# A decoder's state-space stage: decays in PSUM alone, and part of softplus moved to ScalarE and GpSimd

## The chip, the cores and the metric

The kernel runs on one Trainium2 chip, on all 8 cores. Each core takes 8 of the 64 sequences of 128 positions, 128 features wide, and needs nothing from the others. The metric is the device time in microseconds of the slowest core.

## What is computed

Two decoder layers. The first has attention with a bias by distance, cross attention over a context, and a mixture of experts; the second has two state-space (Mamba) layers and a decaying memory, then cross attention and experts. Only the state-space part is touched here. In the reference it reads, for one layer:

```python
xz = x @ in_w.T + in_b
xm, res = jnp.split(xz, 2, axis=-1)
xc = conv1d(xm, conv_w)                       # 4 taps, depthwise, causal
xm = jax.nn.silu(xc + conv_b)
x_dbl = xm @ xp_w.T
delta = jax.nn.softplus(x_dbl[..., :DT_RANK] @ dt_w.T + dt_b)
Bm, Cm = ...                                  # 16 + 16 columns of x_dbl
A = -jnp.exp(A_log)
def step(h, ins):
    d_t, B_t, C_t, u_t = ins
    dA = jnp.exp(d_t[:, :, None] * A)
    h = h * dA + (d_t * u_t)[:, :, None] * B_t[:, None, :]
    y = jnp.einsum('bds,bs->bd', h, C_t)
    return (h, y)
y = (ys + xm * D_ssm) * jax.nn.silu(res)
return y @ out_w.T + out_b
```

There are 256 inner channels and 16 states to each, in fp32. The second layer also sends its output through the memory (`memory_attend`), and a layer norm ends the stage.

## The kernel before

`ssm_phase` does the stage. A core's 8 sequences are taken two at a time (G = 2, so a tile row holds N = 256 positions), through layer one (visits 0 to 3) and then layer two (visits 4 to 7): V = 8 visits, g in the code. The 256 channels are two halves of 128 partitions.

**The loop.** A visit has 16 units (u), each one half of the channels and two of the 16 states (CH = 2), so a unit is 128x512 elements. Two units of the same states make a pair (c = 0 to 7). For a pair,
- ScalarE computes the decays, `decays` (L1777): two Exp of 128x254 elements a unit. They go to a ring in PSUM of three units (`RING`), or, for units 2 and 3 (`SPARE`), to the tile `ss_spare` in SBUF. A decay in the ring waits until the scan three ring units back has ended.
- GpSimd computes the pushes of both units, `push` (L2026), drive times B, 128x1024 elements, at most some three pairs ahead.
- VectorE runs a scan for each unit (`scan`, L1900), then one product with C for both (`weigh`, L1911), which it calls part. Scan and weigh write and read PSUM (`ss_state_ps`).
- TensorE sums part over the states into `ss_y_ps` by matmuls with an identity (`sum_states`, L1592 and L1596). For units in `FOLDED`, every even one, GpSimd first adds the two states of the unit (`fold`, L2038), and one matmul does instead of two. The trace records a matmul in fp32 as two.

**The order.** Each engine has one instruction stream, written out by hand in a function `body` for each engine, with semaphores between them. Beside the pairs of visit g, the same streams prepare visits g + 1 and g + 2 and finish g - 1, at places fixed by c:
- c = 0: ScalarE's two Silu of visit g + 1 with a table load each side (`silus`, L1736 to L1741); VectorE's `gate_y` (L1919) of g - 1.
- c = 1: TensorE `project_bc` (L1569, L1572). c = 2: ScalarE `copy_bc` (L1748, L1749), TensorE `project_delta` (L1579, L1580).
- c = 3: ScalarE `softplus` of g + 1 (L1757 to L1768): Relu and Abs of delta, Exp, Ln, and the square that begins a series for small values; then `scale_x` (L1712) of g + 2.
- c = 4: VectorE `add_out` (L1928), and `log1p` (L1886, L1888, L1891): two products of the series and the maximum of it and the logarithm; TensorE `turn_x`.
- c = 5 to 7: ScalarE `copy_x` (L1717), `copy_u` (L1724), `copy_z` (L1731) of g + 2, each behind a step of TensorE (`turn_x`, `project_u` L1550 to L1553, `project_z` L1561).
- c = 7: GpSimd `deltas` of g + 1 (L1499, L1501), which waits for the maximum.

ScalarE runs `AHEAD` = 2 pairs before: in c it computes the decays of units 2c + 4 and 2c + 5. The rows b_all and c_all come by DMA from DRAM, issued by SyncE (`spread_rows`).

## Time and profile before

| | us |
|---|---|
| timed runs: median of 3 | 782.47 |
| their range | 778.77 to 806.89 |
| the profiled execution: its own time | 778.58 |
| the profiled execution: span of its slowest core (core 6) | 776.8 |
| spans of all cores | 773.4 to 776.8 |
| busy in the span: TensorE, VectorE, ScalarE, GpSimd | 563.9, 576.5, 413.4, 399.3 |
| of this from 282.6 to 576.2 us: TensorE, VectorE, ScalarE, GpSimd | 213.2, 276.3, 179.8, 225.4 |

The time is that of the program, the span that of one core from its first instruction to its last. Busy times count work of an engine only, so an engine that waits for a port inside an instruction is busy by them. Shares over the whole span mix stages with different limits; the last line is for the state-space stage from its first scan to its end.

### The profile page before, as it was taken

What the parts mean: (1) busy time and instruction counts of PE and PEld (TensorE: products, weight loads), DVE (VectorE), ACT (ScalarE), POOL (GpSimd) and SP (SyncE); (2) the same over time, 40 slices, a digit from 0 to 9 for tenths busy, and PEclk for the clock granted to TensorE, in tenths of its full rate; (3) what the DMA queues carried; (4) which work ended last, traced back from release to release, by engine and by line L of the source; (5) the groups of instructions that cost most, each with busy time, mean ns of one, the idle gap of its engine ahead of it and who ended that gap; (6) DMA issues with size and microseconds to landing.
All of it is one profiled execution on the core that took longest, in us unless ns stands there. A gap on an engine that the chain in (4) does not pass through costs nothing. (4 is left out here: it accounts for less than half of the span.)

```text
span 776.8 us, 11304 instructions; the slowest of 8 cores (773.4 to 776.8 us)
## 1 busy us (share of the span) xinstructions
PE 563.9 (73%) x3464; PEld 364.9 (47%) x3464; DVE 576.5 (74%) x1034; ACT 413.4 (53%) x1217; POOL 399.3 (51%) x340
## 2 busy tenths in 40 slices
PE   4687755359893658867787677785766689969895
PEld 1344434235562335544555454554543455545563
DVE  3778845647785069999998989999967556737986
ACT  1588812137463367667575757654313667617552
POOL 4364421214343158888877777868616460403452
PEclk9899955669997668999988979988797675559999
DMA  7750010000000075370625163424000000000000
GB/s 183 193 163 1 2 34 0 0 1 1 2 1 29 2 216 155 64 219 10 208 48 171 17 203 62 157 57 162 0 1 17 1 1 1 1 1 1 1 16 15
DMA packets 20183, 46.98 MB, mean 60 GB/s; under 512 B 6318, under 2 KB 9471, under 8 KB 19354
## 3 DMA queue, kind: packets, MB, share of 16 engines
q1 hardware_dynamic: 20122, 46.25, 20.9%
q8 instruction: 28, 0.46, 0.2%
q14 instruction: 33, 0.27, 0.1%
HBM read 45.46 MB, written 0.79 MB: 60 GB/s over the span
## 5 line engine op out<-in xcount | busy, mean ns | idle before, releaser
L2026 POOL TENSOR_TENSOR ss_push<-ss_b_all,ss_drive 128x1024 f32<-128x1024 f32 x64 | 156.0, 2440 | 25.8 <-DVE ss_drive L1501 25.2
L1777 ACT ACTIVATE ss_decay_ps<-ss_delta,ss_neg_a 128x254 f32<-128x254 f32 x224 | 95.2, 463 | 82.4 <-DVE ss_state_ps L1900 79.4
L1900 DVE TENSOR_TENSOR_SCAN ss_state_ps<-ss_decay_ps,ss_push 128x512 f32<-128x512 f32 x112 | 131.2, 1217 | 8.5 <-POOL ss_push L2026 2.6
L1911 DVE TENSOR_TENSOR ss_part<-ss_state_ps,ss_c_all 128x1024 f32<-128x1024 f32 x64 | 78.3, 1224 | 8.3 <-PE ss_y_ps L1596 6.3
L1596 PE MATMUL ss_y_ps<-ss_part,w_first_ident 128*128 128x256 f32 x256 | 74.3, 418 | 0.0
L2038 POOL TENSOR_TENSOR ss_folded_part<-ss_part 128x256 f32<-128x256 f32 x64 | 47.7, 746 | 49.8 <-DVE ss_part L1911 49.8
L1592 PE MATMUL ss_y_ps<-ss_folded_part,w_first_ident 128*128 128x256 f32 x128 | 46.5, 449 | 27.6 <-POOL ss_folded_part L2038 27.4
L1596 PEld LDWEIGHTS ss_y_ps<-ss_part,w_first_ident 128*128 128x128 f32 x256 | 54.9, 215 | 9.6
L1342 POOL TENSOR_TENSOR em_hid_low<-em_hid,em_hid_high 128x512 f16<-128x512 f32 x24 | 27.7, 1159 | 52.5 <-ACT em_hid_high L1105 51.9
L452 ACT ACTIVATE ca_probs<-ca_scores,ca_neg_max 128x128 f32<-128x128 f32 x128 | 45.7, 402 | 8.4 <-DVE ca_neg_max L518 8.4
L1342 POOL TENSOR_TENSOR gm_hid_low<-gm_hid,gm_hid_high 128x512 f16<-128x512 f32 x24 | 27.8, 1160 | 42.9 <-ACT gm_hid_high L1105 42.4
L525 DVE COPY xa_probsT<-xa_pT 77x512 f32<-77x512 f32 x32 | 21.9, 685 | 30.7 <-PE xa_pT L364 30.7
L452 ACT ACTIVATE xa_probs<-xa_scores,xa_neg_max 128x77 f32<-128x77 f32 x128 | 39.9, 346 | 7.1 <-DVE xa_neg_max L518 6.4
L1592 PEld LDWEIGHTS ss_y_ps<-ss_folded_part,w_first_ident 128*128 128x128 f32 x128 | 23.9, 215 | 39.2 <-POOL ss_folded_part L2038 36.0
L1231 DVE SCALAR_TENSOR_TENSOR em_hid<-em_up_ps,w_moe_d_up_b,em_act_gate 128x512 f32<-128x512 f32 x32 | 23.8, 747 | 20.8 <-ACT em_act_gate L1097 12.2
L364 PE MATMUL xa_pT<-w_first_ident,xa_probs 128*77 128x128 f32 x128 | 31.2, 391 | 7.0 <-ACT xa_probs L452 4.2
L1097 ACT ACTIVATE em_act_gate<-em_gate_ps,w_moe_d_gate_b 128x512 f32<-128x512 f32 x32 | 22.0, 688 | 23.5 <-PE em_gate_ps L975 21.5
L1900 DVE TENSOR_TENSOR_SCAN ss_state_ps<-ss_spare,ss_push 128x512 f32<-128x512 f32 x16 | 32.8, 2095 | 0.1
L525 DVE COPY ca_probsT<-ca_pT 128x512 f32<-128x512 f32 x32 | 22.0, 688 | 14.4 <-PE ca_pT L364 14.3
L1553 PE MATMUL ss_side<-ss_xT,ss_w_tap 128*128 128x256 f32 x96 | 32.0, 480 | 0.0
L364 PEld LDWEIGHTS xa_pT<-w_first_ident,xa_probs 128*77 128x77 f32 x128 | 23.8, 224 | 16.1 <-ACT xa_probs L452 11.8
L452 ACT ACTIVATION_READ_ACCUMULATOR ca_probs<-ca_scores,ca_neg_max 128x1 f32 x128 | 31.0, 242 | 0.0
(416 smaller groups left out, 1597.0 us busy)
## 6 DMA issues: line engine op xcount, KB each, us to landing
ss_b_all<-bc_dram SPq DMA_DIRECT2D x32, 512.0 KB, 9.5
ss_c_all<-bc_dram SPq DMA_DIRECT2D x32, 512.0 KB, 10.7
w_moe_d_gate<-d_gate SPq DMA_DIRECT2D x1, 1024.0 KB
w_moe_d_up<-d_up SPq DMA_DIRECT2D x1, 1024.0 KB
...
```

The lines of the kernel that those rows point to most:

```text
L364: last = nc.tensor.transpose(pT[0:kn, T * hg:T * hg + T], probs[:, n % 2, hg, :], const["ident"][:])
L452: last = nc.scalar.activation(probs[:, u % 2, hg, :], scores[:, n % SCORES, kn * hg:kn * hg + kn], ACT.Exp, bias=neg_max[:, n % SCORES, hg ...
L525: nc.vector.tensor_copy(probsT[:, n % TURNED, :], pT[0:kn, :]).then_inc(copied, 1)
L1342: nc.gpsimd.tensor_tensor(hid_low[:, k % SLOTS, :], hid[:, k % 4, :], hid_high[:, k % SLOTS, :], ALU.subtract).then_inc(hid_low_pool, 1)
L1553: last = nc.tensor.matmul(dst, w_tap[:, i, cols], xT[:, :, i:i + T], start=False, stop=i == TAPS - 1)
L1592: last = nc.tensor.matmul(y_ps[:, h, 0:N], const["ident"][:], folded_part[:, (folds(g, u) - 1) % 2, :], start=False, stop=False)
L1596: last = nc.tensor.matmul(y_ps[:, h, 0:N], const["ident"][:], part[:, u % PARTS, i, :], start=False, stop=u == UNITS - 1 and i == CH - 1)
L1777: last = nc.scalar.activation(seq(decay_at(g, u)[:, i, :]), seq(delta[:, slot, h, :]), ACT.Exp, scale=neg_a[:, h, CH * c + i:CH * c + i + 1])
L1900: nc.vector.tensor_tensor_scan(flat(state_ps[:, n % SLOTS]), flat(decay_at(g, u)), flat(push_all[:, n % PUSHES]), 0.0, ALU.mult, ALU.add). ...
L1911: nc.vector.tensor_tensor(part[:, first:first + 2], state_ps[:], rows, ALU.mult).then_inc(weighted, 1)
L2026: nc.gpsimd.tensor_tensor(push_all[:, first:first + 2], rows, drive[:, slot].unsqueeze(2).to_broadcast([128, 2, CH, N]), ALU.mult).then_in ...
L2038: nc.gpsimd.tensor_tensor(folded_part[:, k % 2, :], part[:, u % PARTS, 0, :], part[:, u % PARTS, 1, :], ALU.add).then_inc(part_folded, 1)
```

## The change

Four things change, all in `ssm_phase`.

- `SPARE` goes. All 16 units have their decays in the ring in PSUM. ScalarE no longer computes by pairs, two ahead, but by units, three ahead: in c those of 2c + 3 and 2c + 4. Each still waits for the scan three units before.
- The series. With e = exp(-|d|), VectorE computed (rising + REST/4) * e, then (ROOT - e) times that, then max(log - LN_ERROR, series). Now ScalarE gives both factors, `falling` = ROOT - e and `rising` = square + REST/4 (the latter by `raise_square`, behind the decays of c = 3), and takes LN_ERROR into the logarithm. GpSimd makes the two products (`products`) behind push 6, and VectorE keeps only the maximum. For visit 0 VectorE makes the products.
- The series no longer lies in the tile conv, but in tiles of its own.
- `FOLDED` is every fourth unit, 0, 4, 8 and 12, not every second.

```diff
-    SPARE = (2, 3)
-    FOLDED, FOLD_BEHIND = tuple(range(0, UNITS, 2)), 6
-    AHEAD = 2
+    FOLDED, FOLD_BEHIND = tuple(range(0, UNITS, 4)), 6
...
+        def products(engine, ops, g, slot):
+
+            engine.wait_ge(falling_ok, g + 1)
+            ops.tensor_tensor(falling[:], falling[:], drive[:, slot], ALU.mult).then_inc(series_ok, 1)
+            engine.wait_ge(rising_ok, g + 1)
+            engine.wait_ge(series_ok, SERIES * g + 1)
+            ops.tensor_tensor(falling[:], falling[:], rising[:], ALU.mult).then_inc(series_ok, 1)
...
-                    nc.scalar.activation(log[:], drive[:, slot], ACT.Ln, bias=1.0).then_inc(log_ok, 1)
-                    act.wait_ge(u_ok, g + 1)
-                    nc.scalar.activation(series[:], drive[:, slot], ACT.Square, scale=0.5, bias=half_shift[:, 0:1]).then_inc(square_ok, 1)
+                    nc.scalar.activation(falling[:], drive[:, slot], ACT.Identity, scale=-1.0, bias=root[:, 0:1]).then_inc(falling_ok, 1)
+                    nc.scalar.activation(rising[:], drive[:, slot], ACT.Square, scale=0.5, bias=half_shift[:, 0:1]).then_inc(square_ok, 1)
+                    nc.scalar.activation(log[:], drive[:, slot], ACT.Ln, scale=1.0 - LN_ERROR, bias=below_one[:, 0:1]).then_inc(log_ok, 1)
+
+                def raise_square(g):
+
+                    act.wait_ge(square_ok, g + 1)
+                    nc.scalar.activation(rising[:], rising[:], ACT.Identity, bias=rest[:, 0:1]).then_inc(rising_ok, 1)
...
-                    after(act, scanned, decay_user(g, u) + 1)
+                    after(act, scanned, n - RING + 1)
...
-                        if c < PAIRS - AHEAD:
-                            terms(g, slot, c + AHEAD)
-                        elif more:
-                            terms(g + 1, 1 - slot, c + AHEAD - PAIRS)
+                        decays_of(g, slot, 2 * c + RING)
+                        decays_of(g, slot, 2 * c + 1 + RING)
                         if g + 2 < V and c == 0:
                             squares(g + 2)
+                        if more and c == 3:
+                            raise_square(g + 1)
...
-                    nc.vector.scalar_tensor_tensor(series[:], series[:], REST / 4, drive[:, slot], ALU.add, ALU.mult).then_inc(series_ok, 1)
-                    dve.wait_ge(series_ok, SERIES * g + 1)
-                    nc.vector.scalar_tensor_tensor(series[:], drive[:, slot], ROOT, series[:], ALU.subtract, ALU.mult, reverse0=True).then_inc(series_ok, 1)
                     dve.wait_ge(series_ok, SERIES * g + 2)
                     dve.wait_ge(log_ok, g + 1)
-                    nc.vector.scalar_tensor_tensor(drive[:, slot], log[:], -LN_ERROR, series[:], ALU.add, ALU.max).then_inc(soft_ok, 1)
+                    nc.vector.tensor_tensor(drive[:, slot], log[:], falling[:], ALU.max).then_inc(soft_ok, 1)
...
+                        if more and c == 6:
+                            products(pool, nc.gpsimd, g + 1, 1 - slot)
```

How ScalarE's stream stands in visit 0 from `copy_bc` (ss_bc_rows) through `softplus` to `scale_x` (ss_xn), before:

```order
L1748 COPY ss_bc_rows<-ss_side 32x256
L1749 COPY ss_rank<-ss_side 64x256
L1777 ACTIVATE ss_decay_ps<-ss_delta,ss_neg_a 128x2x127 x4
L1757 ACTIVATE ss_delta<-ss_side,w_ssm_s_dt_b 128x256 x2
L1760 ACTIVATE ss_drive<-ss_side,w_ssm_s_dt_b 128x256 x2
L1763 ACTIVATE ss_drive<-ss_drive 128x512
L1766 ACTIVATE ss_log<-ss_drive 128x512
L1768 ACTIVATE ss_conv<-ss_drive,ss_half_shift 128x512
L1777 ACTIVATE ss_decay_ps<-ss_delta,ss_neg_a 128x2x127 x4
L1712 ACTIVATE ss_xn<-r_x,ss_mean_sq 128x128 x2
L1777 ACTIVATE ss_decay_ps<-ss_delta,ss_neg_a 128x2x127 x4
```

The same stretch of ScalarE's stream now:

```order
L1738 COPY ss_bc_rows<-ss_side 32x256
L1739 COPY ss_rank<-ss_side 64x256
L1772 ACTIVATE ss_decay_ps<-ss_delta,ss_neg_a 128x2x127 x4
L1747 ACTIVATE ss_delta<-ss_side,w_ssm_s_dt_b 128x256 x2
L1750 ACTIVATE ss_drive<-ss_side,w_ssm_s_dt_b 128x256 x2
L1753 ACTIVATE ss_drive<-ss_drive 128x512
L1756 ACTIVATE ss_falling<-ss_drive,ss_root 128x512
L1757 ACTIVATE ss_rising<-ss_drive,ss_half_shift 128x512
L1758 ACTIVATE ss_log<-ss_drive,ss_below_one 128x512
L1772 ACTIVATE ss_decay_ps<-ss_delta,ss_neg_a 128x2x127 x4
L1763 ACTIVATE ss_rising<-ss_rising,ss_rest 128x512
L1702 ACTIVATE ss_xn<-r_x,ss_mean_sq 128x128 x2
```

The rows look alike, but the decays (x4 is two units) are now those of units 7 and 8 ahead of softplus and 9 and 10 behind it, where they were 8 and 9, then 10 and 11. By the same shift the unit decayed just behind `copy_u` is 15, which was done in the step before. One operation has come into softplus and one behind the decays.

GpSimd's stream in visit 0, from the push of pair 5 to `deltas`, before:

```order
L2026 TENSOR_TENSOR ss_push<-ss_b_all,ss_drive 128x1024
L2038 TENSOR_TENSOR ss_folded_part<-ss_part 128x256
L2026 TENSOR_TENSOR ss_push<-ss_b_all,ss_drive 128x1024
L2038 TENSOR_TENSOR ss_folded_part<-ss_part 128x256
L2026 TENSOR_TENSOR ss_push<-ss_b_all,ss_drive 128x1024
L2038 TENSOR_TENSOR ss_folded_part<-ss_part 128x256
L1499 TENSOR_TENSOR ss_delta<-ss_drive,ss_delta 128x512
```

And now:

```order
L2020 TENSOR_TENSOR ss_push<-ss_b_all,ss_drive 128x1024
L2032 TENSOR_TENSOR ss_folded_part<-ss_part 128x256
L2020 TENSOR_TENSOR ss_push<-ss_b_all,ss_drive 128x1024
L1488 TENSOR_TENSOR ss_falling<-ss_falling,ss_drive 128x512
L1491 TENSOR_TENSOR ss_falling<-ss_falling,ss_rising 128x512
L2020 TENSOR_TENSOR ss_push<-ss_b_all,ss_drive 128x1024
L2032 TENSOR_TENSOR ss_folded_part<-ss_part 128x256
L1481 TENSOR_TENSOR ss_delta<-ss_drive,ss_delta 128x512
```

The fold of unit 6 behind push 6 has gone, and the two products stand there, with push 7 and the fold of unit 8 behind them.

## Rows read from the trace of the kernel before

**Rows 1.** VectorE's timeline, visit 2: start us, us, engine, line, operation, out<-in, count

```profile
357.31 4.61 DVE L1900 TENSOR_TENSOR_SCAN ss_state_ps<-ss_spare,ss_push 128x512 f32<-128x512 f32 x2
...
363.31 2.35 DVE L1900 TENSOR_TENSOR_SCAN ss_state_ps<-ss_decay_ps,ss_push 128x512 f32<-128x512 f32 x2
...
367.05 2.35 DVE L1900 TENSOR_TENSOR_SCAN ss_state_ps<-ss_decay_ps,ss_push 128x512 f32<-128x512 f32 x2
...
374.63 1.10 DVE L1886 SCALAR_TENSOR_TENSOR ss_conv<-ss_conv,ss_drive 128x512 f32<-128x512 f32 x1
```

**Rows 2.** Two lines by source and tile: count, then ns min/median/max

```profile
L1900 DVE TENSOR_TENSOR_SCAN ss_state_ps<-ss_spare,ss_push x16: 1205/1384/3324, 286.3 to 546.6; 128x512 f32<-128x512 f32 x16
...
L146 DVE TENSOR_TENSOR ss_halves<-ss_stats x4: 161/1196/2240, 503.8 to 585.9; 128x2 f32<-128x2 f32 x4
```

**Rows 3.** GpSimd's timeline, visit 2

```profile
357.55 3.27 POOL L2026 TENSOR_TENSOR ss_push<-ss_b_all,ss_drive 128x1024 f32<-128x1024 f32 x1
...
371.41 2.37 POOL L2026 TENSOR_TENSOR ss_push<-ss_b_all,ss_drive 128x1024 f32<-128x1024 f32 x1
374.46 0.73 POOL L2038 TENSOR_TENSOR ss_folded_part<-ss_part 128x256 f32<-128x256 f32 x1 [0.69 <-DVE ss_part L1911]
```

**Rows 4.** VectorE's timeline: the scans of pair 5, visits 0 to 6

```profile
306.89 2.34 DVE L1900 TENSOR_TENSOR_SCAN ss_state_ps<-ss_decay_ps,ss_push 128x512 f32<-128x512 f32 x2
...
341.99 2.34 DVE L1900 TENSOR_TENSOR_SCAN ss_state_ps<-ss_decay_ps,ss_push 128x512 f32<-128x512 f32 x2
...
377.11 2.34 DVE L1900 TENSOR_TENSOR_SCAN ss_state_ps<-ss_decay_ps,ss_push 128x512 f32<-128x512 f32 x2
...
412.84 2.34 DVE L1900 TENSOR_TENSOR_SCAN ss_state_ps<-ss_decay_ps,ss_push 128x512 f32<-128x512 f32 x2
...
449.79 2.34 DVE L1900 TENSOR_TENSOR_SCAN ss_state_ps<-ss_decay_ps,ss_push 128x512 f32<-128x512 f32 x2
...
487.69 2.34 DVE L1900 TENSOR_TENSOR_SCAN ss_state_ps<-ss_decay_ps,ss_push 128x512 f32<-128x512 f32 x2
...
526.33 2.34 DVE L1900 TENSOR_TENSOR_SCAN ss_state_ps<-ss_decay_ps,ss_push 128x512 f32<-128x512 f32 x2
```

**Rows 5.** Waits of VectorE in the stage: us in total, times, longest

```profile
DVE ss_part L1911 <- PE ss_y_ps L1596: 6.3, 5, 2.2
```

**Rows 6.** VectorE's timeline: pair 1, decays in SBUF, visits 0 and 6

```profile
286.32 5.10 DVE L1900 TENSOR_TENSOR_SCAN ss_state_ps<-ss_spare,ss_push 128x512 f32<-128x512 f32 x2
...
507.23 2.34 DVE L1900 TENSOR_TENSOR_SCAN ss_state_ps<-ss_spare,ss_push 128x512 f32<-128x512 f32 x2
```

**Rows 7.** ScalarE's timeline: silus of visit 0, then softplus of visit 2

```profile
289.52 1.28 ACT L1741 ACT_TABLE_LOAD   x1
...
365.44 0.36 ACT L1748 COPY ss_bc_rows<-ss_side 32x256 f32<-32x256 f32 x1
...
368.37 0.87 ACT L1777 ACTIVATE ss_decay_ps<-ss_delta,ss_neg_a 128x254 f32<-128x254 f32 x2 [1.54 <-DVE ss_state_ps L1900]
369.18 0.82 ACT L1757 ACTIVATE ss_delta<-ss_side,w_ssm_s_dt_b 128x256 f32<-128x256 f32 x2
...
372.02 0.70 ACT L1768 ACTIVATE ss_conv<-ss_drive,ss_half_shift 128x512 f32<-128x512 f32 x1
372.63 1.65 ACT L1777 ACTIVATE ss_decay_ps<-ss_delta,ss_neg_a 128x254 f32<-128x254 f32 x4
```

**Rows 8.** TensorE's timeline: the end of project_bc, visits 2 and 6

```profile
361.12 1.05 PE L1572 MATMUL ss_side<-ss_u_in,w_ssm_s_xp_bc 128*32 128x256 f32 x4
...
514.18 1.05 PE L1572 MATMUL ss_side<-ss_u_in,w_ssm_s_xp_bc 128*32 128x256 f32 x4
```

**Rows 9.** Windows: length, busy by engine; last three PEclk, DMA share, GB/s

```profile
357.40:362.20 4.80, 4.73 (x19) 2.73 (x19) 4.77 (x3) 3.67 (x11) 3.42 (x2) 1.00 0.00 0
507.40:515.20 7.80, 7.80 (x20) 4.42 (x20) 7.47 (x7) 0.87 (x2) 4.22 (x5) 0.58 0.00 0
452.40:460.40 8.00, 7.97 (x21) 5.80 (x22) 6.91 (x6) 1.61 (x4) 7.87 (x6) 0.57 0.81 326
```

More of the change, by code:

```diff
@@ L1472, in ssm_phase, with decay_at @@
         folds = lambda g, u: len(FOLDED) * g + sum(1 for f in FOLDED if f <= u)
[L1474 to L1493 removed]
+        def decay_at(n):
+            return decay_ps[:, n % RING]
         def deltas(engine, ops, g, slot):
@@ L1865, in _ @@
                 softplus(0, 0)
+                raise_square(0)
                 copy_x(1)
@@ L1869, in _ @@
                 copy_u(1)
-                for c in range(1, AHEAD):
-                    terms(0, 0, c)
+                decays(0, 0, 2)
                 copy_z(1, 1)
@@ L1993, in _ @@
                 dve.wait_ge(gam, 8)
+                products(dve, nc.vector, 0, 0)
                 log1p(0, 0)
@@ L2075, in _ @@
                 nc.gpsimd.memset(xT[:], 0.0).then_inc(zeroed, 1)
[L2076 to L2078 removed]
                 nc.gpsimd.memset(outT[:], 0.0).then_inc(zeroed, 1)
[L2080 removed]
+                for tile, value in ((half_shift, SHIFT / 2), (root, ROOT), (rest, REST / 4), (below_one, 1.0 - LN_ERROR)):
+                    nc.gpsimd.memset(tile[:], value).then_inc(half_ok, 1)
                 inverse_rms(0)
```

41 lines of the change are left out of this document (13 added, 28 removed).

## The prediction

> **What bounds the kernel now.** The page comes first: the span is 776.8 us on the slowest core, and the program's own profiled time 778.58 us, so 1.8 us lie outside the span. My sum is made against 778.6; the three timed runs have a median of 782.5, 0.5% above it, and a move within 2% either way (763 to 794 us) is about what a measurement of this kernel cannot tell from no change. The edits touch only the state-space stage, some 294 us from 282.6 to 576.2 us. Next comes VectorE's timeline of one visit [rows 1]: scan pair, weighing, scan pair, with no idle time. A pair with decays in PSUM repeats every 3.74 us (363.31 to 367.05). So VectorE sets the pace, and a microsecond taken from it or made idle on it counts in full. Two things there are longer than their work.
>
> First, the pair on decays in SBUF (units 2 and 3): 6.00 us from 357.31 to 363.31, 2.26 more than another pair. Scans of `ss_spare` last from 1205 to 3324 ns, and a product of 128x2 elements with both inputs in SBUF lasts 161 or 2240 ns [rows 2]. GpSimd's push of 357.55 took 3.27 us, that of 371.41 took 2.37 [rows 3]. So a VectorE instruction with two SBUF inputs and a GpSimd push do not run side by side: one waits until the other has ended. Scans that take decays from PSUM, beside the same pushes, last their 1.17 us.
>
> Second, the softplus series: three instructions from 374.63 to 377.11, 2.48 us [rows 1, 4]. The first took 1.10 us, beside the fold of 374.46 [rows 3].
>
> The start of pair 5 in each visit is my clock [rows 4]: 35.10 us from visit 0 to 1, then 35.12, 35.73, 36.95, 37.90, 38.64. The excess from visit 3 on has VectorE waiting for TensorE's sums, 6.3 us in five waits [rows 5], and in visit 6 the work of the memory.
>
> **The change, part by part.** I count in each visit from F, the end of scan 5 (here 363.31 + 2.35 = 365.66).
>
> *Decays in SBUF gone.* In visits 1 to 5 each spare pair costs 2.26 us too much; in visit 6, and so in 7, no push meets it and it costs nothing (2.34 us for both scans) [rows 6]. That is 11.3 us, and 21.4 us remain from the start of pair 5 to the next F (377.11 - 341.99 - 11.45 - 2.26). In visit 0 the pair takes 5.10 us for two scans, 2.8 too long [rows 6]. But there the SBUF decays also gave cover: ScalarE's table loads end at 290.80 [rows 7], and with the ring decay 3 comes only behind them, where pair 1 starts at 286.3. The 2.8 us come back as a wait, and about 1.3 more, as two of ScalarE's new operations are ahead of copy_x there.
>
> *Three VectorE operations become one.* Alone that is 2.48 us less one maximum of about 0.6: 1.9 us a visit, 13 us in seven visits. This is the part that I expect to go nowhere, for the factors arrive late and the maximum meets a push:
> - Relu starts when decay 8 is out, 0.15 + 0.81 us after F, if TensorE has delivered. Today decay 9 is what it follows (368.37), and softplus lasts 3.45 us to the next decays (369.18 to 372.63) [rows 7]. One more 128x512 operation adds 0.6 (the rows have 0.70 for one, with overlap 0.55 to 0.7). Two decays, 1.65, and the new addition of the constant, 0.6, follow. The second factor is ready at F + 7.2.
> - GpSimd has done push 6 by F + 4.4 (today push 7 behind it starts at 371.41, F + 5.7 [rows 3]), and a little later the first product. The second, priced between 0.69 us, VectorE's time for this shape, and 2.37 us, a push of twice the elements, goes in at 1.26, near half a push. It ends at F + 8.5.
> - Push 7 is queued right behind it and waits for nothing: F + 8.5 to 10.85. VectorE reaches the maximum at F + 9.0 (374.63). Both its inputs are in SBUF, so it waits for the push and ends at 11.5. Pair 5 starts at F + 11.6, where today it is 11.45. The gain is zero. If the products are late, push 7 still starts ahead of VectorE, since no semaphore lies between the two on GpSimd.
>
> This waits on a lock, by the trace. The Trainium skill says so too ("SBUF — State Buffer", Who interferes with whom): an operation of VectorE with two SBUF inputs contends with a GpSimd instruction that reads SBUF, and the first to start keeps the port for the whole instruction. By that rule the saving of 1.9 us is spent here; were it untrue for the maximum, the sum would be rival 2.
>
> *TensorE's delivery now shows.* Relu needs the projection of delta, behind project_bc. From the start of pair 1 to its end is 4.86 us in visit 2 (357.31 to 362.17) and about 8 in visit 6 (514.18 + 1.05, from 507.23) [rows 8]; visits 4 and 5 are like 2, visits 1 and 3 take 6.5. The granted clock was 1.00 in the first case (the 2.4 GHz level) and 0.58 in the other (mostly at 1.2 GHz) [rows 9]. F now comes 6.1 us behind the start of pair 1, so project_bc ends at F - 1.2, + 0.45 or + 1.95. Behind it are two copies, 0.36 us for the first and 0.65 for both [rows 7], and two decays. Relu starts 2.3 us after project_bc: 0, 1.7 or 3.2 us later than assumed above. L, from F to pair 5, is then 11.6, 13.3 or 14.8 us. Today log1p has 1.9 us of slack (square done at F + 7.1, used at 9.0), and this slack is gone.
>
> *Unit 15's decay moves behind copy_u.* The chain is: maximum ended, fold 8 0.75, sums of 8 and 9 1.55, project_u P, copies 0.75, decay 15 0.8. That decay is wanted 8.65 us after pair 5's start, so VectorE stands for P - 4.75 us. P is 4.6 us at full clock (visits 0, 1, 5), 6.4 in visit 2, 7.6 in visit 3 and 7.9 in visit 4 (452.4 to 460.4, granted clock 0.57) [rows 9]. The stalls would be 0, 1.65, 2.9 and 3.2, where today the same slow stretches cost 0.66, 1.87 and 2.16, part of the 6.3 of rows 5.
>
> *Fewer folds.* GpSimd drops 32 folds of 0.73 us, 23 us, and adds 14 products, 18 us. It has idle time in both, so this is worth nothing. TensorE gets one matmul more for each of 32 units, about 0.45 us each at full clock, 1.8 a visit, between waits; a share of it could reach the end only at low clock. Bounds: 0 to +6 us; I take 0.
>
> *Start and end.* The first series has the products on VectorE: one more ScalarE operation and the late addition, less one wait, +0.3 us, counted in visit 0. The last visit keeps its end.
>
> *Sum*, by interval to pair 5, new against now: visit 1: 21.4 + 13.3 = 34.7 against 35.1, -0.4. Visit 2: 33.0, -2.1. Visit 3: 34.7 + 1.65 = 36.35, +0.6. Visit 4: 33.0 + 2.9 = 35.9, -1.05. Visit 5: 33.0 + 3.2 = 36.2, -1.7. Visit 6 (its other work as today, 25.6, and 14.8): 40.4, +1.8. Visit 7: 0. Visit 0: +1.3, and its series, L of about 12.5 for 11.7, +1.1, together +2.4. All: -0.5 us. **778.6 - 0.5 = 778 us.** Large savings are given back by waits that the change makes.
>
> **Rivals.**
> 1. *Full clock throughout.* If TensorE's clock stays at 1.00 in these stretches, every L is 11.6 and no stall is left: -2.1, -2.1, -2.7, -3.9, -4.9, -1.4 and 0 in visit 0, 17 us, **761 us**. For: shorter visits and more matmuls. Against: half the stretches have a slow part today, and TensorE still waits ahead of each. Partly so, it lands between.
> 2. *No collision at the maximum* and factors in time: 11.3 + 13 = 24 us, **754 us**. For: the edit's plain arithmetic. Against: the two durations of rows 2, the long push of rows 3, and the queue order on GpSimd.
> 3. *The maximum gets in ahead of push 7* when both are ready. L shrinks by 1.9, but decay 15 comes only 0.65 sooner, so 1.0 to 1.2 is lost again there: about 1 us in seven visits, **771 us**. Against: the push starts without a signal, VectorE needs about 0.1 us for one.
> 4. *Slower.* Place: relu behind project_bc, and decay 15 behind project_u. Price: up to 3.2 us each and visit, if TensorE falls to 1.2 GHz there. With every stretch slow an interval is 21.4 + 14.8 + 3.2 = 39.4 us, some 22 us more in all, **801 us**; with half of the now-full ones slow, **789 us**. It decides from the point where L and the stall together pass 13.7 us a visit, which is what 35.1 leaves.
>
> **How the numbers follow.** The walk with today's mix of clocks, 771 to 787 us with rival 3 in it: 0.50 and 0.10. Rival 1, mostly so (760 to 769): 0.16. Rival 2: 0.06. Rival 4 (788 and over): 0.18. The range leaves out rival 2 and the far ends of 1 and 4: 766 to 790 us. Under 763: rival 2 and the lower third of rival 1, 0.12. Over 794: a good third of rival 4, 0.07. Within 2%: 0.81.
>
> **What would show it.** Right: scans all near 1.2 us and none of 3.3; the maximum lasting 2 to 2.5 us in most visits, ending where push 7 ends, though its shape takes 0.7; GpSimd waiting for `ss_rising` ahead of the second product; ScalarE waiting for project_u with decay 15 behind it, and VectorE idle ahead of scan 15 where the clock is low; intervals of 33 to 36 us. Wrong: a maximum of 0.7 us, or VectorE idle for the series semaphore instead of a long maximum; intervals of 31 us (rival 2); or a long idle time at another place, as ahead of scan 3 in each visit, where I count 1 us of slack.

## The result, and the profile after

The changed kernel takes **793.6 us** (median; 792.4 to 813.9), the kernel before on the same chip 781.4 us: ratio **1.0154**, 95% interval 1.0116 to 1.0193. It is slower, by 12 us or 1.5%: less than the 2% that the prediction took for the limit of what can be told, but the interval does not hold 1. The prediction was 778.0 us with a range of 766 to 790. In some executions of any of these kernels the cores of one die show a lower granted clock and take some per cent longer, as in that of 813.9 us; the ratios leave these out.

The profiled execution took 793.34 us, its span is 791.5 us on core 7 (before: 778.58 and 776.8 us, core 6). VectorE's timeline of visit 2, from pair 2 on, and at the end scan 14 and 15:

```profile
370.63 2.35 DVE L1893 TENSOR_TENSOR_SCAN ss_state_ps<-ss_decay_ps,ss_push 128x512 f32<-128x512 f32 x2
...
378.10 1.23 DVE L1893 TENSOR_TENSOR_SCAN ss_state_ps<-ss_decay_ps,ss_push 128x512 f32<-128x512 f32 x1
381.39 1.23 DVE L1893 TENSOR_TENSOR_SCAN ss_state_ps<-ss_decay_ps,ss_push 128x512 f32<-128x512 f32 x1 [2.06 <-ACT ss_decay_ps L1772]
382.66 1.22 DVE L1904 TENSOR_TENSOR ss_part<-ss_state_ps,ss_c_all 128x1024 f32<-128x1024 f32 x1
383.80 0.41 DVE L1921 TENSOR_TENSOR r_x<-ss_out_ps,r_x 128x256 f32<-128x256 f32 x1
384.19 2.81 DVE L1884 TENSOR_TENSOR ss_drive<-ss_log,ss_falling 128x512 f32<-128x512 f32 x1
386.93 2.33 DVE L1893 TENSOR_TENSOR_SCAN ss_state_ps<-ss_decay_ps,ss_push 128x512 f32<-128x512 f32 x2
...
394.39 1.23 DVE L1893 TENSOR_TENSOR_SCAN ss_state_ps<-ss_decay_ps,ss_push 128x512 f32<-128x512 f32 x1
397.47 1.23 DVE L1893 TENSOR_TENSOR_SCAN ss_state_ps<-ss_decay_ps,ss_push 128x512 f32<-128x512 f32 x1 [1.85 <-ACT ss_decay_ps L1772]
```

Against [rows 1, 4] three things are to be seen. No scan is long any more. VectorE, which had no idle time in this stretch, stands 2.06 us ahead of scan 9 and 1.85 us ahead of scan 15. And the one maximum lasts 2.81 us, longer than the three operations of before together (2.48 us). From F, the end of scan 5 (370.63 + 2.35 = 372.98), to pair 5 it is 13.95 us, where it was 11.45.

GpSimd's timeline of the same stretch:

```profile
375.00 2.35 POOL L2020 TENSOR_TENSOR ss_push<-ss_b_all,ss_drive 128x1024 f32<-128x1024 f32 x1
379.45 1.27 POOL L1488 TENSOR_TENSOR ss_falling<-ss_falling,ss_drive 128x512 f32<-128x512 f32 x1 [2.11 <-ACT ss_falling L1756]
382.88 1.27 POOL L1491 TENSOR_TENSOR ss_falling<-ss_falling,ss_rising 128x512 f32<-128x512 f32 x1 [2.15 <-ACT ss_rising L1763]
384.11 2.35 POOL L2020 TENSOR_TENSOR ss_push<-ss_b_all,ss_drive 128x1024 f32<-128x1024 f32 x1
386.41 1.17 POOL L2032 TENSOR_TENSOR ss_folded_part<-ss_part 128x256 f32<-128x256 f32 x1
```

Push 7 (384.11 to 386.46) starts 0.08 us ahead of the maximum (384.19), which ends 0.5 us after it: a wait of 2.1 us and 0.69 of work. GpSimd itself stands idle for 2.1 us ahead of each product, since the factors come late. ScalarE shows why:

```profile
373.31 0.36 ACT L1738 COPY ss_bc_rows<-ss_side 32x256 f32<-32x256 f32 x1 [2.38 <-issue]
...
373.85 1.66 ACT L1772 ACTIVATE ss_decay_ps<-ss_delta,ss_neg_a 128x254 f32<-128x254 f32 x4
376.33 0.84 ACT L1747 ACTIVATE ss_delta<-ss_side,w_ssm_s_dt_b 128x256 f32<-128x256 f32 x2 [0.83 <-PE ss_side L1570]
...
380.51 1.65 ACT L1772 ACTIVATE ss_decay_ps<-ss_delta,ss_neg_a 128x254 f32<-128x254 f32 x4
382.10 0.70 ACT L1763 ACTIVATE ss_rising<-ss_rising,ss_rest 128x512 f32<-128x512 f32 x1
...
395.84 0.84 ACT L1714 ACTIVATE ss_conv<-ss_side,ss_u_bias 128x256 f32<-128x256 f32 x2 [5.62 <-PE ss_side L1543]
```

TensorE's timeline beside it: the end of project_bc, the sums of units 2 and 3, project_delta.

```profile
372.18 1.05 PE L1562 MATMUL ss_side<-ss_u_in,w_ssm_s_xp_bc 128*32 128x256 f32 x4
373.16 1.99 PE L1586 MATMUL ss_y_ps<-ss_part,w_first_ident 128*128 128x256 f32 x8
375.09 0.70 PE L1569 MATMUL ss_side<-ss_rank,w_ssm_s_dt 64*128 64x256 f32 x2
375.62 0.59 PE L1570 MATMUL ss_side<-ss_rank,w_ssm_s_dt 64*128 64x256 f32 x2
```

For copy_bc the profile names no releaser, but it starts 0.08 us behind the end of project_bc (372.18 + 1.05 = 373.23). Relu waits for project_delta, which stands behind the sums. It starts at 376.33, F + 3.35; decays 9 and 10 stand behind all of softplus (380.51), and the last addition, which product 2 needs, behind them (382.10). copy_u waits 5.62 us for project_u, and decay 15 stands behind it.

TensorE's granted clock, in windows from the row of zeros to the end of project_bc, visits 2 to 4 (length, busy by engine, PEclk, DMA share, GB/s), answers to [rows 9]:

```profile
366.90:373.30 6.40, 6.40 (x20) 3.66 (x21) 6.14 (x6) 4.03 (x13) 5.64 (x5) 0.73 0.00 0
404.40:410.80 6.40, 6.40 (x20) 3.70 (x21) 6.14 (x6) 4.01 (x14) 5.63 (x5) 0.73 0.00 0
441.90:448.30 6.40, 6.40 (x20) 3.68 (x21) 6.14 (x6) 4.03 (x13) 5.64 (x5) 0.73 0.00 0
```

Visits 1 and 5 have the same 6.4 us and 0.73. Before, this stretch took 6.4 us in visits 1 and 3 and 4.8 or 4.7 us at 1.00 in visits 2, 4 and 5. The waits of VectorE in the stage, where the 6.3 us of [rows 5] are gone:

```profile
DVE ss_state_ps L1893 <- ACT ss_decay_ps L1772: 28.4, 14, 4.7
```

In the changed kernel pair 5 starts at 312.14, 349.49, 386.93, 424.40, 461.92, 499.46 and 540.99: intervals of 37.35, 37.44, 37.47, 37.52, 37.54 and 41.53 us, where [rows 4] give 35.10 to 38.64. These six hold 9.4 of the 14.7 us by which the span grew. The rest: 2.5 from the first maximum to pair 5 of visit 0, 1.1 in the next interval, 3.3 in the end of the stage, from the last gate_y to the last write of r_x (there the granted clock was 0.57 from 591.4 to 606.8, before 0.91 from 575.6 to 587.7; this part lies behind the 576.2 us to which the busy times of before are given), 2.8 ahead of the first maximum, -4.3 behind the stage. The 2.8 us are within what traces scatter: the first maximum started at 277.9 us before, and at 279.8 and 281.7 in two kernels below that leave this part as it was. All this compares one core with one core. The eight cores run the same program, and they do not agree:

| us | six intervals | end of the stage | behind it |
|---|---|---|---|
| before, cores 0, 2, 5, 6 | 219.4 to 219.5 | 12.1 | 187.2 to 189.5 |
| before, cores 1, 3, 4, 7 | 216.1 to 216.2 | 14.9 | 184.6 to 187.5 |
| changed, all eight | 226.7 to 229.5 | 15.4 to 15.5 | 184.7 to 185.1 |

So the visits are slower on every core, by 7 us at the least. The last two columns go against each other: in the kernel with push 7 first, below, six cores have 12.1 and 189.0 to 189.1, and two have 13.2 and 184.8. The 3.3 us at the end and the -4.3 us behind it are best taken together; why they go together was not followed up.

### The profile page after: what moved, and what is told of

It reads as the page before. It is cut to its first block and busy times, and to the rows that moved or that the text cites. A ratio compares the mean times of both kernels' runs of the same rounds, so it can differ in the third digit from the quotient of the medians.

```text
span 791.5 us, 11397 instructions; the slowest of 8 cores (786.3 to 791.5 us)
## 1 busy us (share of the span) xinstructions
PE 581.6 (73%) x3528; PEld 382.4 (48%) x3528; DVE 568.0 (72%) x1020; ACT 425.3 (54%) x1233; POOL 390.8 (49%) x323
## 5 line engine op out<-in xcount | busy, mean ns | idle before, releaser
L1893 DVE TENSOR_TENSOR_SCAN ss_state_ps<-ss_decay_ps,ss_push 128x512 f32<-128x512 f32 x128 | 152.1, 1220 | 37.0 <-ACT ss_decay_ps L1772 28.4
L2020 POOL TENSOR_TENSOR ss_push<-ss_b_all,ss_drive 128x1024 f32<-128x1024 f32 x64 | 149.8, 2349 | 34.6 <-DVE ss_drive L1483 25.5
L1772 ACT ACTIVATE ss_decay_ps<-ss_delta,ss_neg_a 128x254 f32<-128x254 f32 x256 | 107.4, 463 | 45.8 <-DVE ss_state_ps L1893 43.7
L1586 PE MATMUL ss_y_ps<-ss_part,w_first_ident 128*128 128x256 f32 x384 | 108.8, 429 | 4.0 <-DVE ss_part L1904 4.0
L1586 PEld LDWEIGHTS ss_y_ps<-ss_part,w_first_ident 128*128 128x128 f32 x384 | 81.9, 217 | 23.8 <-DVE ss_part L1904 7.3
L2032 POOL TENSOR_TENSOR ss_folded_part<-ss_part 128x256 f32<-128x256 f32 x32 | 26.3, 821 | 41.1 <-DVE ss_part L1904 41.1
L1582 PE MATMUL ss_y_ps<-ss_folded_part,w_first_ident 128*128 128x256 f32 x64 | 25.0, 479 | 28.8 <-POOL ss_folded_part L2032 28.8
L1714 ACT ACTIVATE ss_conv<-ss_side,ss_u_bias 128x256 f32<-128x256 f32 x16 | 6.7, 470 | 46.4 <-PE ss_side L1543 46.4
L364 PE MATMUL ca_pT<-w_first_ident,ca_probs 128*128 128x128 f32 x128 | 23.2, 311 | 9.9 <-ACT ca_probs L452 6.2
L1229 DVE TENSOR_TENSOR gm_hid<-gm_up_ps,gm_act_gate 128x512 f32<-128x512 f32 x32 | 21.8, 685 | 11.2 <-PE gm_up_ps L975 8.3
```

Of the source, the lines that this page charges most:

```text
L364: last = nc.tensor.transpose(pT[0:kn, T * hg:T * hg + T], probs[:, n % 2, hg, :], const["ident"][:])
L1582: last = nc.tensor.matmul(y_ps[:, h, 0:N], const["ident"][:], folded_part[:, (folds(g, u) - 1) % 2, :], start=False, stop=False)
L1586: last = nc.tensor.matmul(y_ps[:, h, 0:N], const["ident"][:], part[:, u % PARTS, i, :], start=False, stop=u == UNITS - 1 and i == CH - 1)
L1772: last = nc.scalar.activation(seq(decay_at(n)[:, i, :]), seq(delta[:, slot, h, :]), ACT.Exp, scale=neg_a[:, h, CH * c + i:CH * c + i + 1])
L1893: nc.vector.tensor_tensor_scan(flat(state_ps[:, n % SLOTS]), flat(decay_at(n)), flat(push_all[:, n % PUSHES]), 0.0, ALU.mult, ALU.add).the ...
L2020: nc.gpsimd.tensor_tensor(push_all[:, first:first + 2], rows, drive[:, slot].unsqueeze(2).to_broadcast([128, 2, CH, N]), ALU.mult).then_in ...
```

## The experiments

Ratios are to the kernel before on the same chip, in brackets the 95% interval. The groups of runs were made on different chips, so where a run is compared with the changed kernel, it is by the two ratios, and the difference is uncertain by some 3 to 4 us. "Interval" is from pair 5 to pair 5 in visits 1 to 5, L from F to pair 5. Where project_bc is said to take 4.7 or 6.4 us, the stretch from the row of zeros to its end is meant.

### One part of the change at a time, on the kernel before

**No decays in SBUF** (ScalarE by pairs as before, series and folds as before).

```diff
-    SPARE = (2, 3)
+    SPARE = ()
```

> Only the decays in SBUF are taken out; ScalarE keeps its order by pairs, two ahead, the series stays on VectorE and every second unit is folded. My theory (the new order of ScalarE's stream and the late factors cost the time, not the ring): scans all near 1.2 us, no wait ahead of scan 9 or of scan 15, the step from pair 5 to pair 5 falls from about 35.1 to about 32.9 us in visits 1 to 5, and the kernel is some 11 us faster than before (0.986). Rival (three PSUM slots are too few, the SBUF decays gave the cover): VectorE waits 2 us or more for a decay in each visit, and it is 0.995 or slower.

769.6 us, **0.9856** [0.9818, 0.9894]: -11 us, as the theory had it. Intervals are 33.4 to 34.6 us. Visit 0 pays one wait of 1.83 us at scan 4 for the cover that is gone.

**The same, with ScalarE by units.**

```diff
-                            terms(g, slot, c + AHEAD)
...
+                        decays_of(g, slot, 2 * c + RING)
+                        decays_of(g, slot, 2 * c + 1 + RING)
```

> As the first one, but ScalarE goes by units, three ahead, as in the changed kernel; the series stays on VectorE and the folds stay. My theory: decay 9 now stands behind softplus, and softplus waits for TensorE, so VectorE waits ahead of scan 9 by about 1.3 us (not 2.06, as softplus is one operation shorter), and 0 to 1.5 ahead of scan 15; with the wait ahead of scan 3 in visit 0 this gives back most of the 11 us: 0.994 to 1.002 of before. Rival (the order is harmless and the longer softplus alone makes scan 9 late): no wait there, as fast as the first one.

771.2 us, **0.9880** [0.9834, 0.9925]. I had expected 0.994 or more. The order by units brings 10.9 us of waits for decays in eight places, but takes away the waits for TensorE's sums (5.2 us in six places with pairs). It costs some 1.5 us by the medians.

**The series alone** (factors by ScalarE, two products on GpSimd, one maximum).

> Only the series is moved: two factors by ScalarE, two products by GpSimd, the maximum on VectorE; the decays in SBUF, ScalarE's order by pairs and the folds are those of before. My theory: relu stands about 3.5 us behind the end of scan 5, the second factor is ready some 6.5 us later, product 2 and push 7 follow, so the maximum lasts 2 us or more or is waited for and pair 5 starts at 14 us instead of 11.5: 2.5 to 2.8 us in seven visits, some 18 us slower (1.023). Rival (VectorE has two operations less, the move pays): 5 to 12 us faster.

796.8 us, **1.0198** [1.0152, 1.0244], as the theory had it: L is 14.1 us in visits 1 to 5. This is not a matter of TensorE: project_bc takes 4.7 us in each of them, as at full clock. In this order relu follows decay 9, which waits for scan 6, and starts at F + 3.5 however early TensorE is. VectorE's timeline, visit 1:

```profile
349.92 2.81 DVE L1905 TENSOR_TENSOR ss_drive<-ss_log,ss_falling 128x512 f32<-128x512 f32 x1 [2.29 <-POOL ss_falling L1511]
```

It waits for product 2, and starts when that has ended; by then push 7 has started too (349.84 to 352.18), and the maximum waits for it. The part of the change that was to take 1.9 us a visit from VectorE costs 15 us in all when it is the only change.

**Fewer folds alone.**

```diff
-    FOLDED, FOLD_BEHIND = tuple(range(0, UNITS, 2)), 6
+    FOLDED, FOLD_BEHIND = tuple(range(0, UNITS, 4)), 6
```

> Only the folds: one unit in four instead of one in two. My theory: this is worth little, GpSimd was not the limit and TensorE's extra matmuls fall into its waits: 0.996 to 1.005. Rival (TensorE is the hidden limit, its 1.8 us more a visit all count): 10 to 14 us slower, with the waits of the weighing for TensorE well above the 6.3 us of before.

790.2 us, **1.0118** [1.0075, 1.0162]. My theory falls; the rival's 10 to 14 us is about right (9 measured), and so is its sign, longer waits for TensorE: 11.9 us for 6.3. VectorE's waits for sums, then the windows of TensorE's project_u, visits 2 and 3 (columns as above):

```profile
DVE ss_part L1911 <- PE ss_y_ps L1596: 11.9, 6, 2.5
```

```profile
385.50:393.30 7.80, 7.79 (x21) 5.68 (x22) 6.89 (x6) 1.58 (x4) 7.67 (x5) 0.57 0.61 210
423.10:430.90 7.80, 7.80 (x21) 5.69 (x22) 6.85 (x6) 1.55 (x4) 7.67 (x5) 0.58 0.68 253
```

project_u takes 7.8 us in visits 1 to 4, with a granted clock near 0.57; before it took 7.6 and 7.9 us in visits 3 and 4, and 4.7 or 6.4 in the others. The wait for the sums that stand behind it is then 2.5 us in each.

**Two of these folds at a time.** Left out are those of units 2 and 6, then those of 10 and 14.

> The kernel before with the folds of units 2 and 6 alone left out (two of the four that the change drops). Theory A: the loss of fewer folds (9 us alone) comes from units 10 and 14, whose sums stand just ahead of project_z and of the sum that closes a visit, with project_bc behind it: no change here, 780 to 783 us, ratio 0.998 to 1.003. Theory B: every fold counts alike through TensorE's extra matmul and its granted clock: half of the loss, 1.005 to 1.007.

> The kernel before with the folds of units 10 and 14 alone left out. Theory A: all or nearly all of the loss of the four, ratio 1.009 to 1.013, with VectorE's waits for TensorE ahead of weighings up from 6.3 us to about 11. Theory B: half of it, 1.005 to 1.007.

784.8 us, **1.0038** [1.0006, 1.0070], and 783.9 us, **1.0030** [0.9995, 1.0065]. Each half costs 2 to 3 us by its ratio, so theory A, which gave 1.009 to 1.013 to the late two, falls. Both ratios lie under those of theory B; whether the halves together cost less than the four (0.7% for 1.2%) the intervals leave open. The traces of the slowest cores do part them: from pair 5 of visit 0 to that of visit 6 the early two cost 0.4 us, the late two 3.4 us, all four 5.4 us. Without units 2 and 6 project_u takes what it took before (4.7, 4.7, 6.4, 7.6, 7.9 us in visits 0 to 4). Without 10 and 14 it takes 4.7, 6.3, 7.8, 7.8, 7.8 us, with intervals of 37.5 us in visits 3 and 4. Within this last run, with one program, the six intervals take 222.8 to 222.9 us on two cores and 216.5 to 218.1 on the other six. As far as these traces show, the cost is not so much a matmul as the share of visits in which the slow clock falls on a step that is waited for.

### Undoing one thing in the changed kernel

**All folds back.**

> The changed kernel with every second unit folded again. The folds alone cost 9 us on the kernel before, by waits of the weighing for TensorE, at project_bc and project_u below full clock in nearly each visit. If TensorE's load and clock delay relu in the changed kernel too (my theory), this gains 5 to 10 us on it (1.002 to 1.009 of before) and project_bc is short (4.7 us from gate_y instead of 6.4) in most visits. If the changed kernel is slow by ScalarE's longer stream alone (rival), project_bc may go as it likes, and it stays at 1.013 to 1.017.

789.3 us, **1.0115** [1.0091, 1.0139], 3 us less than the changed kernel, which is within the noise of the two ratios. The number lies between the theory's and the rival's, and project_bc is short (4.7 us) in one visit of five, not in most. There L is 12.1 us, in the other four 13.7. Waits for decays are still 25.9 us.

**Decay 9 ahead of softplus.**

```diff
                             if c == 3:
+                                decays_of(g, slot, 9)
                                 softplus(g + 1, 1 - slot)
...
-                        decays_of(g, slot, 2 * c + RING)
+                        if c != 3 or not more:
+                            decays_of(g, slot, 2 * c + RING)
```

> The changed kernel with the decay of unit 9 ahead of softplus instead of behind it. Its wait of 2.06 us ahead of scan 9 in each visit goes. Theory A (the chain relu, factors, product 2, push 7, maximum sets pair 5, and the wait ahead of scan 9 stood in front of a wait for that chain): relu is not earlier, only one decay less lies between softplus and the second factor, so 0.8 us a visit is gained, some 5 us: 1.008 of before, and the maximum waits longer for its semaphore. Theory B (the wait ahead of scan 9 is the cost): all 2.06 us of six visits and the 2.5 of visit 6 are gained, 14 us: 0.997.

796.9 us, **1.0225** [1.0189, 1.0261]: neither theory. Visit 2, ScalarE and then VectorE:

```profile
378.27 0.87 ACT L1772 ACTIVATE ss_decay_ps<-ss_delta,ss_neg_a 128x254 f32<-128x254 f32 x2 [1.75 <-DVE ss_state_ps L1895]
379.09 0.82 ACT L1747 ACTIVATE ss_delta<-ss_side,w_ssm_s_dt_b 128x256 f32<-128x256 f32 x2
```

```profile
386.14 2.82 DVE L1886 TENSOR_TENSOR ss_drive<-ss_log,ss_falling 128x512 f32<-128x512 f32 x1 [1.52 <-POOL ss_falling L1491]
388.88 2.33 DVE L1895 TENSOR_TENSOR_SCAN ss_state_ps<-ss_decay_ps,ss_push 128x512 f32<-128x512 f32 x2
```

The wait ahead of scan 9 is gone, and a wait of 1.5 us for product 2 stands in its place. L is 13.3 us, 0.6 less than in the changed kernel, but the wait ahead of scan 15 is 2.4 to 2.7 us, some 0.7 more, and the interval is 37.6 us as in that kernel. So the 2 us ahead of scan 9 lay beside the chain relu, factors, product 2, push 7, maximum. That chain sets L; the wait was under its cover. And relu again starts at F + 3.5, behind decay 9, though project_bc takes 4.7 us in all five visits: full clock there is of no use to this order. Why the kernel is slower than the changed one is not in these visits; the two traces differ by 1.7 us up to pair 5 of visit 0, 1.1 in the six intervals and 6.4 behind the last gate_y.

**project_delta ahead of the sums of units 2 and 3.**

> The changed kernel with TensorE's project_delta ahead of the sums of units 2 and 3 instead of behind them. Relu waits for it 0.83 us in each visit. If that wait is on the chain to the maximum (theory), pair 5 starts 0.8 us earlier in each visit: 5 us gained, 1.009 of before. If ScalarE's own decays are what is late (rival), nothing: 1.015.

788.9 us, **1.0105** [1.0081, 1.0129], 4 us less than the changed kernel, near the 5 us of the theory. Relu starts 2.2 to 2.3 us behind project_bc, where it takes 3.1 in the changed kernel; the wait ahead of scan 9 is 0.74 us or nothing, and the intervals are 35.6 to 36.7 us. Project_bc is at full clock in visits 2 and 4, and L is 11.5 us there and 13.0 in the others. On all eight cores the six intervals gain 6 to 11 us; part of it is lost behind them (254.5 us from pair 5 of visit 6 to the end of the traced core, for 250.5).

**Push 7 ahead of the products.**

```diff
-                        push_and_fold(g, slot, c)
-                        if more and c == 6:
+                        push(g, slot, c)
+                        if more and c == 7:
                             products(pool, nc.gpsimd, g + 1, 1 - slot)
+                        fold_behind(g, c)
```

> The changed kernel with GpSimd's two products behind push 7 instead of ahead of it (fold 8 behind them). If the maximum waits for push 7 on a port that both engines need, it now meets only fold 8 (0.73 us): its duration falls from 2.8 to some 1.4 us, pair 5 starts 1.4 us earlier, fold 8 and project_u about 2.5 us earlier, so the wait ahead of scan 15 goes as well: 2.5 to 3 us in most visits, 15 to 20 us, 0.992 to 0.996 of before. Rival (the maximum is slow of itself, or waits for something else of GpSimd's): it stays at 2.8 us and little is gained.

773.5 us, **0.9908** [0.9889, 0.9927], 19 us less than the changed kernel by the ratios, from an exchange of two rows on GpSimd. Visit 2, GpSimd and then VectorE:

```profile
369.65 4.67 POOL L2020 TENSOR_TENSOR ss_push<-ss_b_all,ss_drive 128x1024 f32<-128x1024 f32 x2
374.29 1.26 POOL L1488 TENSOR_TENSOR ss_falling<-ss_falling,ss_drive 128x512 f32<-128x512 f32 x1
377.59 1.27 POOL L1491 TENSOR_TENSOR ss_falling<-ss_falling,ss_rising 128x512 f32<-128x512 f32 x1 [2.04 <-ACT ss_rising L1763]
378.82 0.72 POOL L2032 TENSOR_TENSOR ss_folded_part<-ss_part 128x256 f32<-128x256 f32 x1
```

```profile
376.10 1.23 DVE L1893 TENSOR_TENSOR_SCAN ss_state_ps<-ss_decay_ps,ss_push 128x512 f32<-128x512 f32 x1 [2.11 <-ACT ss_decay_ps L1772]
...
378.89 1.20 DVE L1884 TENSOR_TENSOR ss_drive<-ss_log,ss_falling 128x512 f32<-128x512 f32 x1
380.02 2.33 DVE L1893 TENSOR_TENSOR_SCAN ss_state_ps<-ss_decay_ps,ss_push 128x512 f32<-128x512 f32 x2
```

Push 7 now fills the time in which GpSimd waited for the factors. The maximum meets only fold 8, and lasts 1.20 us. L is 12.4 us (13.94), the wait ahead of scan 15 is gone, the interval is 34.2 us (37.5). The wait of 2.1 us ahead of scan 9 is as it was, and project_bc takes 6.4 us in visits 1 to 5, as in the changed kernel: the gain owes nothing to a faster clock there.

**Fold 8 behind the sums of delta as well.**

> The changed kernel with GpSimd's order push 7, products, sums of delta, fold 8 (the kernel with push 7 first had fold 8 ahead of the sums of delta, 773.5 us). Theory A: the long maximum is only the port. Nothing of GpSimd is then beside it: it lasts 0.7 us instead of 1.2 and 2.8, and pair 5 starts 0.5 us sooner behind it. But fold 8 now waits for the maximum and the two sums, some 3 us later than before, and TensorE's sums of unit 8 and project_u stand behind it, with decay 15 behind project_u: with 1.3 us of slack there, a stall of 1 to 2 us ahead of scan 15 comes back. Net 774 to 782 us, ratio 0.992 to 1.003. Theory B: fold 8 is off the path, and the 0.5 us a visit is kept: 770 us, 0.986.

798.0 us, **1.0210** [1.0154, 1.0266]. Visit 2, VectorE and then GpSimd:

```profile
386.75 0.69 DVE L1884 TENSOR_TENSOR ss_drive<-ss_log,ss_falling 128x512 f32<-128x512 f32 x1
387.36 2.34 DVE L1893 TENSOR_TENSOR_SCAN ss_state_ps<-ss_decay_ps,ss_push 128x512 f32<-128x512 f32 x2
...
400.10 1.23 DVE L1893 TENSOR_TENSOR_SCAN ss_state_ps<-ss_decay_ps,ss_push 128x512 f32<-128x512 f32 x1 [3.57 <-ACT ss_decay_ps L1772]
```

```profile
388.86 1.26 POOL L1483 TENSOR_TENSOR ss_drive<-ss_delta,ss_u_in 128x512 f32<-128x512 f32 x1
390.09 0.73 POOL L2032 TENSOR_TENSOR ss_folded_part<-ss_part 128x256 f32<-128x256 f32 x1
```

This is the collision by itself, and the other chain by itself. With nothing of GpSimd beside it the maximum lasts its 0.69 us in every visit: the rest of the 2.81 was the port. But fold 8 comes 2.7 us behind pair 5's start instead of ahead of it, and the sums, project_u, copy_u and decay 15 follow: 3.57 us ahead of scan 15, interval 37.6 us. Theory A has the place right; its price for the stall (1 to 2 us) is too small, and so its net of 774 to 782 us is missed by 16.

**Decay 15 ahead of copy_u.**

```diff
+                        if c == 6:
+                            decays_of(g, slot, 2 * c + RING)
                         if g + 2 < V and c == 6:
                             copy_u(g + 2)
...
-                        decays_of(g, slot, 2 * c + RING)
+                        if c != 6:
+                            decays_of(g, slot, 2 * c + RING)
```

> The changed kernel with unit 15's decay issued ahead of copy_u instead of behind it, nothing else. Theory A: this one place in ScalarE's queue is what turns a late project_u into idle VectorE; the stalls ahead of scan 15 (10.4 us in six visits) go, and little of it comes back: 783 to 786 us, ratio 1.002 to 1.007, intervals of 35.7 to 36.3 us. Theory B: the visit is held at 37.5 us by a loop that does not pass through decay 15 (relu, factors, product 2, push 7, maximum), as the run with decay 9 first suggests: the stall goes, another takes its place, intervals of 37.5 us, ratio 1.013 to 1.017.

785.3 us, **1.0019** [0.9977, 1.0062], 8 us less than the changed kernel by the medians and 11 by the ratios; theory A, at the low end of its range. The trace is of an execution of 779.9 us, one of the two fastest of ten. Its intervals are 34.5, 34.5, 35.1, 35.2 and 35.7 us: more than the stall of 1.85 us has gone, though VectorE now stands 1.2 us ahead of scan 3 in each visit. Windows from zeros to project_bc, visits 1 to 3:

```profile
327.90:332.60 4.70, 4.70 (x19) 2.71 (x19) 3.50 (x3) 4.67 (x13) 3.38 (x5) 1.00 0.00 0
362.40:367.10 4.70, 4.69 (x19) 2.73 (x19) 3.51 (x3) 4.67 (x13) 3.39 (x5) 1.00 0.00 0
396.90:401.60 4.70, 4.65 (x19) 2.73 (x19) 3.50 (x3) 4.67 (x13) 3.38 (x4) 1.00 0.00 0
```

With project_bc at full clock L is 11.48 us in visits 1, 2, 3 and 5, and in visit 4, where it takes 6.4 us again, 12.85. Part of this is the new wait, which moves F itself: project_bc ends at F - 2.5 here, and at F - 1.4 at full clock with project_delta first.

### Towards a faster kernel

**Push 7 first, with all folds; then project_delta first as well; then unit 8 not folded.**

> Push 7 ahead of the products, and a fold every second unit as before. Theory A: the folds cost TensorE time whatever the order of GpSimd, through the sums and the granted clock: 3 to 4 us come back as in the run of the changed kernel with all folds, 770 us, ratio 0.987. Theory B: the folds mattered only because project_u fed the stall ahead of scan 15, which the new order has taken away: 773.5 us, 0.991, no change.

> The same with TensorE's project_delta ahead of the sums of units 2 and 3. Theory A: the wait of 2.1 us ahead of scan 9 (decay 9 behind softplus, behind project_delta) is what is left of the loss, and goes: 8 waits, 16 us, of which the chain relu, factors, products, maximum keeps a part, since it starts at most 1.2 us sooner. Intervals of 32.5 to 33.5 us instead of 34.2, 760 to 765 us, ratio 0.974 to 0.981. Theory B: TensorE is the bound of these visits, and the time comes back as VectorE's wait ahead of a weighing: 769 us or more, 0.986.

> The same with unit 8 alone not folded, so that nothing of GpSimd lies beside the maximum, and project_u waits for no fold. Theory A: the maximum lasts 0.7 us instead of 1.2, and each interval to pair 5 is 0.5 us shorter: 3.5 us less than the kernel with all folds. Theory B: a fold that is missing costs more on TensorE (one matmul more and the clock behind it) than the maximum gains: same or 1 to 2 us slower than that kernel.

773.6 us, **0.9896** [0.9854, 0.9938]; 772.3 us, **0.9885** [0.9849, 0.9921]; 771.1 us, **0.9848** [0.9792, 0.9905]. In the first the folds make no difference to the median (theory B; the interval would allow theory A too), though project_bc is at full clock in four of five visits there and in none with fewer folds; project_u is longer in turn (5.4 to 6.2 us, 4.8 with fewer). The second gains 1 us of the 9 or more that theory A had; the number is near theory B's, but its mechanism is not seen, for VectorE's waits for sums are 0.2 to 0.8 us. There was little left to gain: in the first kernel the wait ahead of scan 9 is already 1.8 us in one visit and 0.2 in four, and waits of 1.4 to 1.7 us for product 2 have taken its place. In the third the maximum lasts 0.69 us and the intervals are 32.8 to 33.5 us, 1.0 us shorter on average; the medians differ by 1.2 us, within their scatter.

**The first kernel of all, with project_delta first and unit 8 not folded.**

> The fastest kernel so far (the kernel before with every decay in the ring, 769.6 us) with project_delta ahead of the sums of units 2 and 3, and unit 8 not folded, so that the first product of the series on VectorE meets nothing (1.10 us there today beside fold 8, 0.7 alone). Theory A: 0.4 us a visit at the product, and no other place moves: 766 to 768 us, ratio 0.981 to 0.984. Theory B: TensorE's waits (5.2 us ahead of weighings in that kernel) grow with the matmul that is added, and eat it: 769 to 772 us, 0.985 to 0.989.

773.9 us (median of all six executions), **0.9852** [0.9795, 0.9908]. The product does last 0.7 us, and VectorE's waits for sums grow from 5.2 to 9.5 us. No gain: theory B.

The plain removal of the SBUF decays (769.6 us, 0.9856) and the last of the three above (771.1 us, 0.9848) are the fastest, and beat both kernels; which of the two is faster these runs do not tell.

## Why the prediction was wrong

**Right: the spare pair.** 11.3 us less a little in visit 0; the first run gave -11 us.

**Right by luck: visit 0.** It comes out 2.5 us longer, for a predicted 2.4. But the prediction had 1.3 us of it ahead of F and 1.1 in the series, L being 12.5. The walk put the wait for decay 3 in the right place (VectorE stands 4.71 us ahead of scan 3), yet all 2.5 us lie ahead of F, and L is 11.74 us, where it was 11.72.

**Right: the maximum meets push 7.** Predicted to last 2 to 2.5 us in most visits, it lasts 2.8 in all seven, and 0.69 where GpSimd does nothing beside it. The Trainium skill's rule that VectorE's second SBUF input and GpSimd's reads exclude each other ("SBUF — State Buffer", Who interferes with whom) agrees with the trace in both directions, and the maximum is as long without the wait ahead of scan 9 as with it.

**The step that failed: the start of relu, and with it L.** The walk had L = 13.3, 11.6, 13.3, 11.6, 11.6 in visits 1 to 5. It measured 13.94 in all five: 8.3 us more. From relu on the walk holds: it has 10.6 us from relu to pair 5 (F + 0.96 to F + 11.6), and 10.6 us it is in all five visits, as in the runs with all folds back, with project_delta first and with decay 15 first. But relu starts at F + 3.35 in each visit, for a predicted F + 0.96 or F + 2.7. Two terms are wrong.

- *The clock at project_bc*, 5.1 of the 8.3 us. The walk took the clocks visit by visit from the trace of before, three of them at 1.00. All visits of the changed kernel fell on the slow case. The walk treats the mix of clocks as a property of the program that the change leaves alone. It is not even the same on all cores of the kernel before: four have other intervals than the one whose trace was read (the table above). The mechanism of rival 4 was this one, priced at 789 with half of the fast visits slow, and 801 with everything slow; I gave it 0.18.
- *The way from project_bc to relu*, 3.2 of the 8.3 us. It was priced at 2.3 us, by ScalarE's two copies and two decays alone. It takes 3.1, as project_delta stands behind the sums of units 2 and 3 on TensorE (373.16 to 375.15). It takes 2.7 with all folds back, where there is one matmul less, and 2.2 to 2.3 with project_delta first.

Full clock at project_bc is not enough in every order of the streams: with the series alone and with decay 9 first project_bc takes 4.7 us in all five visits, and L is 14.1 and 13.3 us.

**The stall ahead of scan 15** was to be P - 4.75, with P = 4.6 to 7.9: 0, 0, 1.65, 2.9, 3.2. P is 5.3 to 5.5, and the stall 1.7 to 1.9 in each: 9.2 us for 7.8. The sum over the visits is near by luck. The formula would give 0.65. The term in it that was mis-sized is the 1.55 us for the sums of units 8 and 9. TensorE's timeline, visit 2 of the changed kernel:

```profile
387.64 1.22 PE L1582 MATMUL ss_y_ps<-ss_folded_part,w_first_ident 128*128 128x256 f32 x2 [3.76 <-POOL ss_folded_part L2032]
388.65 1.91 PE L1586 MATMUL ss_y_ps<-ss_part,w_first_ident 128*128 128x256 f32 x4
390.36 1.06 PE L1540 MATMUL ss_side<-ss_xT,ss_w_tap 128*128 128x256 f32 x2
```

They take 2.7 us (387.64 to 390.36): the slow clock falls on them, and on the first matmuls of project_u.

**Fewer folds were taken at nothing,** with bounds of 0 to +6. They cost 9 us alone, about 3 in the changed kernel (within noise), and by the medians nothing once push 7 is first.

**The wait ahead of scan 9** (2.06 us in each of visits 1 to 5) was not foreseen: the walk has decay 9 behind softplus, but no wait for it. It cost little of its own, for without it the chain of the series still ended at F + 13.3, and the rest came back ahead of scan 15.

**The end of the stage** was taken as it was, and took 3.3 us more, at a granted clock of 0.57 for 0.91, with 4.3 us less behind it.

Together, in the span: L +8.3, stall +1.4, the rest of these five visits +1.4 (21.7 us a visit for 21.4), visit 6 +1.1, the interval behind it +1.1, the end +3.3, and from outside -4.3 and +2.8: 15.1 of the 15.2 us between the predicted -0.5 and the measured +14.7.

**Still open** is why the clock falls where it does. In visit 2 of the changed kernel TensorE idled 2.34 us ahead of the row of zeros and then had 0.73; before it idled 1.89 us, with decay 15 first 1.84 us, and had 1.00. But with decay 9 first it idled 2.34 us and the stretch took 4.7 us, and with project_delta first it idled 2.34 us in each of visits 1 to 5, where the stretch took 6.4 us in three and 4.7 in two. Idle time ahead does not settle it alone. Six kernels with different waits also have intervals between 37.3 and 37.9 us in two or more visits in a row (the changed one, decay 9 first, fold 8 last, fewer folds, without folds 10 and 14, the series alone), and none of these runs shows what holds that number.
